# Making the last two groups' features inside an attention's first chunk, and fetching the first destination rows apart

**Profile.** One profiled execution on the slowest core, in us unless ns is written; L12 is line 12 of the kernel. 1 busy time (PEld: TensorE's weight loads), 2 busy tenths in 40 slices (PEclk: granted clock), 3 DMA queues, 4 the chain that ended last, 5 costly groups with the idle time before them and its releaser, 6 DMA issues. The chain is left out here.

```text
span 813.4 us, 21039 instructions
## 1 busy us (share of the span) xinstructions
PE 737.5 (91%) x8477; PEld 680.7 (84%) x8477; DVE 605.7 (74%) x1364; ACT 463.6 (57%) x911; POOL 23.0 (3%) x27
## 2 busy tenths in 40 slices
PE   8888888888998999999999849999964999997997
PEld 6656666657997999999999749999963999996997
DVE  7999999997447345533444689999978989996732
ACT  2888898893004023212122668999666899973600
POOL 2000000000000000000000000111000011100000
PEclk9999999999998999999999979999965999999999
DMA  4000000000995000000000410666651099996901
GB/s 143 13 12 12 13 7 1 2 2 16 398 415 205 2 2 1 2 2 2 2 14 26 127 35 21 226 226 212 212 193 52 18 194 195 211 205 188 178 26 36
DMA packets 121661, 78.14 MB, mean 96 GB/s; under 512 B 98088, under 2 KB 116058, under 8 KB 121432
## 3 DMA queue, kind: packets, MB, share of 16 engines
q1 hardware_dynamic: 121216, 75.89, 33.5%
q10 hardware_dynamic: 344, 0.85, 0.3%
HBM read 30.46 MB, written 25.79 MB: 69 GB/s over the span
## 5 line engine op out<-in xcount | busy, mean ns | idle before, releaser
L1896 PE MATMUL banks<-loose,adjacency 128*128 128x194 f16 x1250 | 213.2, 248 | 0.0
L663 PE MATMUL banks<-y_sb,adjacency 128*128 128x192 f16 (+1 forms) x1875 | 165.2, 248 | 1.0 <-DVE h_sb L910 0.8
L663 PEld LDWEIGHTS banks<-y_sb,adjacency 128*128 128x128 f16 x1875 | 160.7, 98 | 1.8 <-DVE h_sb L910 1.0
L486 PEld LDWEIGHTS counts<-hot_code,hot_row 128*128 128x128 f16 x1568 | 93.5, 101 | 61.5 <-DVE hot_code L361 35.9
L1895 PE MATMUL banks<-x_sb,gat_masks 128*128 128x194 f16 x820 | 142.1, 249 | 1.8 <-DVE adjacency L1802 1.8
L486 PE MATMUL counts<-hot_code,hot_row 128*128 128x100 f16 (+3 forms) x1568 | 123.1, 219 | 20.2 <-DVE hot_code L361 14.4
L1866 ACT ACTIVATE gat_masks<-y_sb,node_scalars 128x640 bf16<-128x640 f32 x164 | 121.9, 828 | 4.0 <-PEq L117 4.0
L1896 PEld LDWEIGHTS banks<-loose,adjacency 128*128 128x128 f16 x1250 | 122.7, 98 | 0.4
L361 DVE TENSOR_TENSOR hot_code<-codes_iota,unpacked 128x600 f16<-128x600 f16 x196 | 96.9, 556 | 0.0
L604 ACT ACTIVATE adjacency<-counts 128x800 f16<-128x800 f32 x98 | 81.5, 832 | 17.2 <-PE counts L486 17.1
L1895 PEld LDWEIGHTS banks<-x_sb,gat_masks 128*128 128x128 f16 x820 | 80.6, 98 | 3.6 <-DVE y_sb L1798 1.9
(11 more groups left out here) (238 smaller groups left out, 1020.5 us busy)
## 6 DMA issues: line engine op xcount, KB each, us to landing
kept_adj<-adjacency SPq DMA_DIRECT2D x5, 4000.0 KB, 31.8
adjacency<-kept_adj SPq DMA_DIRECT2D x25, 800.0 KB, 9.2
y_sb<-a_dst_rows SPq DMA_DIRECT2D x10, 320.0 KB, 3.7
window_keys<-edge_keys SPq DMA_DIRECT2D x187, 5.0 KB
residual<-h_sb SPq DMA_DIRECT2D x5, 240.0 KB, 2.0
kept_x<-x_sb SPq DMA_DIRECT2D x1, 1200.0 KB, 4.6
loose<-residual SPq DMA_DIRECT2D x5, 240.0 KB, 3.5
x_sb<-kept_x SPq DMA_DIRECT2D x5, 240.0 KB, 4.9
```

Of the source, the lines that this page charges most:

```text
L486: last = nc.tensor.matmul(counts[:, 2 * (p % HELD) + i, start:end], hot_row[:, q % 2, b * QUAD + w, :], hot_codes(q % 2, b)[:, w, start - ...
L663: return nc.tensor.matmul(k.ps[:, j % G, 0:cols], k.ADJ[:, i, j * P:(j + 1) * P], y[:, i, 0:cols], start=i == 0, stop=i == NT - 1)
L1896: return nc.tensor.matmul(bank[:, 2 * BC:4 * BC], under_of(x)[:, q * P:(q + 1) * P], features[1][:, i, :], start=False, stop=i == NT - 1)
```

**Starting point.**

| | us |
|---|---|
| median of 3 runs | 817.02 (815.36 to 817.5) |
| profiled execution | 815.22 |
| its span in the profile | 813.4 |
| busy: TensorE (PE) | 737.5 |
| busy: VectorE (DVE) | 605.7 |
| busy: ScalarE (ACT) | 463.6 |
| first and last mask of the attentions start | 479.3 and 726.7 |
| `wide` written, first attention | 478.6 to 478.8 |
| first mask, first attention | 479.29 |
| first mask, second attention | 624.33 |

**Task.**

```python
def _gat_conv(x, src, dst, W, a_src, a_dst, b, n_nodes):
    h = x @ W.T
    alpha_s = h @ a_src
    alpha_d = h @ a_dst
    e = _leaky(alpha_s[src] + alpha_d[dst], NEG_SLOPE_ATT)   # slope 0.2
    m = jax.ops.segment_max(e, dst, num_segments=n_nodes)
    ex = jnp.exp(e - m[dst])
    z = jax.ops.segment_sum(ex, dst, num_segments=n_nodes)
    alpha = ex / z[dst]
    msg = h[src] * alpha[:, None]
    return jax.ops.segment_sum(msg, dst, num_segments=n_nodes) + b
...
h = _gat_conv(x, src, dst, W1, att_src1, att_dst1, b1, N)
h = _leaky(_graph_norm(h, gn_weight, gn_bias, gn_mean_scale), NEG_SLOPE_ACT)
h = _gat_conv(h, src, dst, W2, att_src2, att_dst2, b2, N)
```

**Patch.** VectorE's six operations on the last features (`low` of group 3, `scaled` and `low` of group 4) and ScalarE's four (`high` of groups 3 and 4) leave the preparation and are issued from the first chunk of the attention: `high` behind masks 3 and 12, `low(3)` behind unit 4, `scaled(4)` behind unit 5, `low(4)` behind unit 7 (units 0 to 3 are one step each, the later ones three: unit 4 is steps 4 to 6, unit 6 is steps 10 to 12). One mask buffer, which shares memory with the scaled features, is not given out before step 22. The largest value of the last group is taken from PSUM. The `alpha_d` rows are turned, copied, stored in two parts: tiles 0 to 9 early, the others later. Filler matmuls move: 12 at the end of the preparation, 6 in place of 22 at the start of the attention.

```diff
-    HT = [k.spare[0:C, a * G * P:(a + 1) * G * P] for a in range(2)]
+    turned = c.enter_context(nc.sbuf_tensor(f"{name}_turned", [C, 2, G * P], F32))
+    HT = [turned[:, a, :] for a in range(2)]
+    destinations = [c.enter_context(nc.sbuf_tensor(f"{name}_rows{n}", [rows, P], F32)) for n, rows in enumerate((2 * G, NT - 2 * G))]
...
     def largest(dve, g):
+        source = tiles(k.Hg, g) if g < NG - 1 else products(g)
+        if g < NG - 1:
+            dve.wait_ge(s.emptied_a, g + 1)
...
         sp.wait_ge(s.ad_copied, 1)
-        sp.dma_start(d.a_dst, HT[0][0:NT, 0:P]).then_inc(s.ad_stored, 16)
+        sp.dma_start(d.a_dst[0:2 * G, :], destinations[0][:, :]).then_inc(s.ad_stored, 16)
         sp.wait_ge(s.ad_stored, 16)
         for ch in range(2):
             load_destinations(k, d, sp, ch, k.row_ready[ch])
+        sp.wait_ge(s.ad_copied, 2)
+        sp.dma_start(d.a_dst[2 * G:NT, :], destinations[1][:, :]).then_inc(s.ad_stored, 16)
+        sp.wait_ge(s.ad_stored, 32)
...
             evict(g)
-            if g >= 2:
-                low(g - 2)
+            if 2 <= g < NG - 1:
+                low(dve, g - 2)
+            if 1 <= g < NG - 1:
+                scaled(dve, g - 1)
             if g >= 1:
-                scaled(g - 1)
                 largest(dve, g - 1)
...
-        low(NG - 2)
-        scaled(NG - 1)
+        low(dve, NG - 3)
...
-        low(NG - 1)
+        scaled(dve, NG - 2)
...
+            if g == NG - 1:
+                copy_rows(0)
+        act.wait_ge(s.sized, NG)
+        empty(NG - 1)
         factor(NG - 1)
-        empty(NG - 1)
-        act.wait_ge(s.ad_turned, 1)
-        nc.scalar.activation(HT[0][0:NT, 0:P], k.ps[0:NT, 2, 0:P], ACT.Copy).then_inc(s.ad_copied, 1)
+        copy_rows(1)
         nc.scalar.activation(k.in_norm[:, :], k.a_d[:, :], ACT.Exp, scale=1 - SLOPE).then_inc(s.exp_ready, 1)
-        high(NG - 2)
-        high(NG - 1)
...
+            if g == 3:
+                pe.wait_ge(s.emptied_d, 2)
+                nc.tensor.transpose(k.ps[0:2 * G, 6, 0:P], k.a_d[:, 0:2 * G], k.ident[:, :]).then_inc(s.ad_turned, 1)
...
         nc.tensor.matmul(k.ps[:, 7, 0:4], k.ones[0:4, :], ext[0:4, 5:9], start=True, stop=True).then_inc(s.ex_rows, 1)
+        keep_busy(nc, k, 0, 12)
...
+HIGH_AFTER, LOW_AFTER, SCALED_AFTER, SCALED_UNTIL = (3, 12), (4, 7), 5, 22
...
-            given, held_to = [], [0] * len(slots)
+            given, held_to = [], [0] * (len(slots) - 1) + [SCALED_UNTIL]
...
+                if u == LOW_AFTER[0]:
+                    k.low_of(dve, NG - 2)
+                if u == SCALED_AFTER:
+                    k.scale_of(dve, NG - 1)
+                if u == LOW_AFTER[1]:
+                    k.low_of(dve, NG - 1)
...
+            if x == SCALED_UNTIL:
+                act.wait_ge(k.low_ready, 2 * NG)
...
                 if x >= UNBRANCHED:
                     step(act, x)
+                if x in HIGH_AFTER:
+                    k.high_of(act, NG - 2 + HIGH_AFTER.index(x))
...
+                if ch == 0 and i % G == 0:
+                    pe.wait_ge(k.low_ready, 2 * (i // G + 1))
...
-            keep_busy(nc, k, 1, 22)
+            keep_busy(nc, k, 1, 6)
```

More of the change, by code:

```diff
@@ L1224, in prepare_attention @@
     size = c.enter_context(nc.sbuf_tensor(f"{name}_size", [P, NG], F32))
-    scratch = [c.enter_context(nc.sbuf_tensor(f"{name}_scaled", [P, G * BC], F32))[:, :], flat(k.H[:, :, :])[:, 0:G * BC]]
+    scratch = [k.scaled, flat(k.H[:, :, :])[:, 0:G * BC]]
     scratch = [a.rearrange("p (t f) -> p t f", f=BC) for a in scratch]
-    HT = [k.spare[0:C, a * G * P:(a + 1) * G * P] for a in range(2)]
+    turned = c.enter_context(nc.sbuf_tensor(f"{name}_turned", [C, 2, G * P], F32))
+    HT = [turned[:, a, :] for a in range(2)]
+    destinations = [c.enter_context(nc.sbuf_tensor(f"{name}_rows{n}", [rows, P], F32)) for n, rows in enumerate((2 * G, NT - 2 * G))]
     if not first:
@@ L1233, in largest, with scaled, low, high @@
     def largest(dve, g):
-        dve.wait_ge(s.emptied_a, g + 1)
-        dve.tensor_reduce(size[:, g:g + 1], tiles(k.Hg, g)[:, :, 0:C], axis=mybir.AxisListType.XY, op=ALU.max,
-                          apply_absolute_value=True).then_inc(s.sized, 1)
+        source = tiles(k.Hg, g) if g < NG - 1 else products(g)
+        if g < NG - 1:
+            dve.wait_ge(s.emptied_a, g + 1)
+        dve.tensor_reduce(size[:, g:g + 1], source[:, :, 0:C], axis=mybir.AxisListType.XY, op=ALU.max,
+                          apply_absolute_value=True).then_inc(s.sized, 1)
+    def scaled(dve, g):
+        dve.wait_ge(s.emptied_a, g + 1)
+        dve.wait_ge(s.exp_ready, 2 * (g + 1))
+        if g == 0 and first:
+            dve.wait_ge(k.residual_stored, NG * 16)
+        if g == 0 and first:
+            dve.wait_ge(s.turned, 2)
+        for a in range(2):
+            if g:
+                dve.wait_ge(s.low_ready, 2 * (g - 1) + a + 1)
+            dve.tensor_tensor(scratch[a], tiles(k.Hg, g)[:, :, 0:BC], group(factors[a], g).unsqueeze(2).to_broadcast([P, G, BC]),
+                              ALU.mult).then_inc(s.t_ready, 1)
+    def low(dve, g):
+        for a in range(2):
+            dve.wait_ge(s.high_ready, 2 * g + a + 1)
+            into = tiles(features[a], g)
+            nc.vector.scalar_tensor_tensor(out=into[:, :, BC:2 * BC], in0=scratch[a], scalar=FEATURE_SCALE, in1=into[:, :, 0:BC],
+                                           op0=ALU.mult, op1=ALU.subtract).then_inc(s.low_ready, 1)
+    def high(act, g):
+        if g == 0 and first:
+            act.wait_ge(k.x_stored, 16)
+        for a in range(2):
+            act.wait_ge(s.t_ready, 2 * g + a + 1)
+            nc.scalar.activation(tiles(features[a], g)[:, :, 0:BC], scratch[a], ACT.Copy, scale=FEATURE_SCALE).then_inc(s.high_ready, 1)
     def turned_banks(g):
@@ L1272, in evict @@
             dve.tensor_copy(group(k.a_s, g), products(g)[:, :, C]).then_inc(s.emptied_d, 1)
[L1274 to L1292, removed]
         chain(dve.memset(k.Hg[:, :, C:C + 1], 1.0))
@@ L1340, in _ @@
         chain(dve.tensor_scalar(k.wide[0:1, 0:1], ext[0:1, 0:1], ext[0:1, 9:10], SMALL, ALU.max, ALU.is_gt))
+    k.low_of, k.scale_of, k.high_of, k.low_ready = low, scaled, high, s.low_ready
+    k.late = s.emptied_a, s.exp_ready, s.t_ready, s.high_ready, s.low_ready
     @block.scalar
@@ L1354, in empty @@
             nc.scalar.activation(tiles(k.Hg, g)[:, :, 0:C], products(g)[:, :, 0:C], ACT.Copy).then_inc(s.emptied_a, 1)
[L1356 to L1361, removed]
         def normalised(g, out, function, scale, shift):
@@ L1367, in normalised, with copy_rows @@
             return last
+        def copy_rows(part):
+            act.wait_ge(s.ad_turned, part + 1)
+            rows = destinations[part]
+            nc.scalar.activation(rows[:, :], k.ps[0:rows.shape[0], (6, 2)[part], 0:P], ACT.Copy).then_inc(s.ad_copied, 1)
         if not first:
@@ L1388, in _ @@
             if g >= 2:
-                high(g - 2)
+                high(act, g - 2)
+            if g == NG - 1:
+                copy_rows(0)
+        act.wait_ge(s.sized, NG)
+        empty(NG - 1)
         factor(NG - 1)
-        empty(NG - 1)
-        act.wait_ge(s.ad_turned, 1)
-        nc.scalar.activation(HT[0][0:NT, 0:P], k.ps[0:NT, 2, 0:P], ACT.Copy).then_inc(s.ad_copied, 1)
+        copy_rows(1)
         nc.scalar.activation(k.in_norm[:, :], k.a_d[:, :], ACT.Exp, scale=1 - SLOPE).then_inc(s.exp_ready, 1)
-        high(NG - 2)
-        high(NG - 1)
     @block.tensor
@@ L1438, in _ @@
         pe.wait_ge(s.emptied_d, NG)
-        nc.tensor.transpose(k.ps[0:NT, 2, 0:P], k.a_d[:, :], k.ident[:, :]).then_inc(s.ad_turned, 1)
+        nc.tensor.transpose(k.ps[0:NT - 2 * G, 2, 0:P], k.a_d[:, 2 * G:NT], k.ident[:, :]).then_inc(s.ad_turned, 1)
         pe.wait_ge(s.extremes, 1)
+        pe.wait_ge(s.ad_copied, 1)
         nc.tensor.transpose(k.ps[0:4, 6, 0:P], ext[:, 0:4], k.ident[:, :]).then_inc(s.ex_turned, 1)
@@ L2271, in network @@
         k.wide = sb("wide", [1, 1], I32)
+        k.scaled = sb("scaled", [P, G * BC], F32)[:, :]
         k.att_weights_2 = sb("att_weights_2", [C, C + 2], F32)[:, :]
@@ L2281, in _ @@
                 nc.clear_and_free_semaphores(built)
-        passed = [s for s in k.held if s not in k.row_ready]
+        passed = [s for s in k.held if s not in (*k.row_ready, *k.late)]
         k.adj_first, *k.adj_back = semaphores(nc, k, "reload", "first " + " ".join(f"back_{m}" for m in range(NG)))
```

**Outcome.** The edit cost 0.91% of the run time.

The kernel after takes 823.24 us (median of 3 runs, 822.98 to 824.16) against 817.02 us: a ratio of 1.0091, with a 95% interval of 1.0075 to 1.0108. It is slower by about 6.2 us. Its profiled execution took 822.98 us, with a span of 821.2 us, 7.8 us above that of before.

The account below looks back on a forecast made before the run. VectorE was taken to bound each preparation's end, and TensorE, with hardly a gap, the attention after its first chunk. Net of the 3.3 us sooner start, 2.6 plus 0.6 us late, twice, is 6.4 us: likeliest 823.5 us, range 814.5 to 829.

Parts of the forecast that it names:

- main step: Attention's first chunk: ScalarE's two copies after mask 12 wait for VectorE's late scaling of group 4; TensorE 2.6 us late.
- The sooner start: Preparation's tail: six VectorE operations removed, 0.57 us apart; flag and first mask about 3.4 us sooner, taken as 3.3.
- The ring of waits: First chunk: ScalarE waits for VectorE's scaling, masks of steps 10 to 12 finish at 496.4, TensorE is 2.6 us late.
- The last low parts: First chunk: TensorE about 0.6 us later still, behind VectorE's last low parts.
- The step that was mis-sized: Both attentions: 2.6 us late plus about 0.6 us more, 3.2 us per attention, twice, or 6.4 us.
- a possible extra: Attention's first chunk: a TensorE gap of nearly 4 us could lower its clock and cost more; no size given.
- The way to the other side: Masks already made hide ScalarE's stall; each attention keeps its 3.3 us, time 810.4 us; faster given 0.2.

**Why the prediction was right in its main step, and where it missed.**

The main cause of the measured outcome is the place of two ScalarE copies. They stand behind mask 12 and need a scaling that VectorE does only after the low parts of group 3 and two mask operations; ScalarE waited 2.87 us there, VectorE then waited 2.83 us for the next masks, and TensorE stood still for 3.54 us ahead of step 10. With nothing but these two copies put behind mask 15 the kernel took 818.95 us instead of 823.24, TensorE's gap was 0.63 us, and 5.7 of the 7.7 us that the two attentions had lost in the traces came back.

- **The sooner start.** Forecast: the flag that chooses the way of the attention, and the first mask, about 3.3 us sooner in each attention. Measured from the last copy of `alpha_s`: the flag came 3.43 and 3.09 us sooner, the first mask 3.01 and 3.06 us. Right in mechanism and nearly in size. The forecast had taken 3.3 in place of 3.4 us because 12 filler matmuls might hold the end of the preparation; they did not, as without them the first mask came 1.09 us behind the flag, against 1.14; what held it is open. The rows of the destinations were there in time: the first mask was released by the end of the preparation's block.
- **The ring of waits.** Forecast: the two copies end at 495.25 by the times of the kernel before, less 3.3 is about 492; measured 492.50. VectorE's matrices of steps 10 to 12 were forecast for 496.4 and came at 496.90, in a trace whose last copy of `alpha_s` stands 0.2 us later. TensorE was to be 2.6 us late at step 10; it was about 2.9 us late. (The forecast put this step of the kernel before at 493.8, with 0.81 us a step; ten matmuls 0.083 us apart make 0.83, and about 494.0.) The Trainium skill says, on the page "PSUM — Partial Sum Buffer", in "Engine vs sequencer instructions", that the queues of ScalarE and VectorE are strictly first in, first out; the trace agrees: mask 13 was made only behind the copies, at 492.40, while with the copies behind mask 15 it came right behind mask 12, so its rows and buffer were at hand.
- **A wait that the forecast left out.** ScalarE stood for 1.40 us ahead of mask 10, for a mask buffer, as one buffer is held back until step 22. It did not set the loss: with that buffer free the kernel took 823.91 us, and the wait for the scaling grew from 2.87 to 4.00 us.
- **The last low parts,** which VectorE makes ahead of the matrices of step 16. Forecast 0.6 us more; in the first attention the gap ahead of step 16 was 0.28 us, and in the second there was none.
- **The step that was mis-sized: 3.2 us per attention, the same in both.** The first lost 3.36 us. The second lost 4.34 us, as behind its gap of 2.94 us TensorE's granted clock was 0.50 for 3 us, with matmuls 0.16 us apart instead of 0.083. The forecast named this as a possible extra, but had no price for it. The Trainium skill, "TensorE: Matmul & The Clock Gate", "Part 1: The HAM clock gate", says that the clock knows two levels, 1.2 and 2.4 GHz; the two spacings, nearly two to one, agree.
- **The total.** 823.5 us was forecast and 823.24 measured, well inside 814.5 to 829. The closeness is partly luck: in the two profiled executions the attentions lost 7.7 us, not 6.4, the terms of the sum were off both ways (more at step 10 and by the clock, less behind the last low parts), and the stages ahead vary by up to 2.6 us between executions.
- **The way to the other side,** 810.4 us if masks made ahead hid the stall, was further off than it was written. With the ten moved operations left out altogether, the first attention ended only 1.58 us sooner than before, although its first mask came 2.9 us sooner: TensorE, once its work was under way, waited 1.12 us once and then for nobody in the first chunk, and was at the half clock until about 489.1, before the change until about 484.2. Even without the stall, the sooner start was worth about half of what it looks like, with the fillers of this change; with others it was not run.

What the rest of the change costs is only partly settled. With the features made in the preparation again and all else as changed, the kernel took 819.66 us, 0.45% over before. In the traces 1.9 us of that are in the attentions, where ScalarE waited 0.61 and 1.40 us for the mask buffer that is held back, and 2.1 us ahead of the first, where no code differs and executions vary by as much. With the copies behind mask 15 and the buffer free it took 817.84 us, 0.19% over before (0.05 to 0.33%); ScalarE still waited 1.83 us for the scaling, and VectorE 0.70 us for the masks behind the copies. The later copies together with the fillers of before were not run.

**What to carry to other kernels.**

Work that is moved off a serial tail into a pipeline must be placed where its input is ready on the engine that runs in order: an instruction that waits stops everything queued behind it, and in a ring of three engines one wait of 2.9 us is passed on as a wait of 2.8 and a gap of 3.5 us. Before such a move, look whether the engine that ends the stage is fed just in time there; in the first chunk of this one TensorE had no lead yet, and what a late step cost did not come back later. A sooner first instruction is worth only what the last engine of the pipeline can use: here 1.6 of 2.9 us, with TensorE at the half clock for longer than before.

**What the runs showed of the hardware that was not expected.**

TensorE's clock did not follow the length of a gap alone. Behind a gap of 3.54 us in the first attention of the kernel after it stayed full (a matmul every 0.083 us). Behind 2.94 us in the second it was at the half level at once, and behind 3.55 us in the first attention with the fillers of before it fell to it 1.4 us after the matmuls had begun again (one every 0.16 us from 499.9). In that run the clock fell behind a gap of 2.34 us too, the one ahead of 486.00: before it the matmuls had come every 0.083 us, and from 0.4 us behind 486.00 they came every 0.16 us. And an earlier start of TensorE did not bring an earlier full clock: in the kernel after the attention's matmuls began at 479.16 and came at the half clock until about 488.2, with a stop of 2.13 us ahead of 484.36; in the kernel before they began at 482.74, with 22 fillers ahead of them and no stop from 480.42 until the clock rose, and came at the full clock from about 484.3.
